# Mixing stage: statistics and inverse roots of four pairs of tiles at a time

### Which function is being tuned?

```python
def _layernorm(x, axis=-1, eps=1e-05):
    m = jnp.mean(x, axis=axis, keepdims=True)
    v = jnp.var(x, axis=axis, keepdims=True)
    return (x - m) / jnp.sqrt(v + eps)
...
# _L0_ffn_ref: the end of the first mixture
routed = jnp.zeros_like(xf).at[tok_ids].add(y)
return (routed + shared).reshape(b, s, h)
...
# _L1_attn_ref: the start of the second attention
nx = _layer_norm(x)
h = nx @ expand
q = h[..., :QK_DIM]
k = h[..., QK_DIM:2 * QK_DIM]
linear = h[..., 2 * QK_DIM:2 * QK_DIM + EXPAND_DIM]
pre_gelu = h[..., 2 * QK_DIM + EXPAND_DIM:]
gated = linear * jax.nn.gelu(pre_gelu, approximate=False)
...
h = h + _L0_ffn_ref(_layernorm(h, axis=-1), ...)
h = h + _L1_attn_ref(_layernorm(h, axis=-1), ...)
```

### What does the change do?

The first 56 tiles, 28 pairs, are treated in seven batches of four pairs: in the first of four turns DVE takes the statistics of all eight tiles and POOL raises 16 values per row to the power in one instruction. The 13 pairs after them remain batches of one. The buffers of the statistics and inverse roots grow to four pairs, in two copies as before, and a copy is written again only when the batch that used it is normalised. The constant -1/2 gets a wider tile, set at the start of the stage. The diff without its declarations of tiles and semaphores:

```diff
+    MOST = 4
+    EARLY = FIRST // 2 // MOST * MOST
+    BATCHES = [(a, MOST) for a in range(0, EARLY, MOST)] + [(a, 1) for a in range(EARLY, PAIRS)]
+    BATCH_OF = {a + o: (b, o) for b, (a, count) in enumerate(BATCHES) for o in range(count)}
...
+        def batch(turn):
+
+            a = pair(turn, SUM)
+            b, o = BATCH_OF[a] if a is not None else (None, None)
+            return b if o == 0 else None
+
+        def normalised(b):
+
+            return 2 * (BATCHES[b - 2][0] + BATCHES[b - 2][1]) if b >= 2 else 0
...
             @block.gpsimd
             def _(pool):
+                pool.memset(half[:], -0.5).then_inc(s_half, 1)
+                pool.wait_ge(s_half, 1)
                 pool.memset(w_qk[:], 0.0).then_inc(s_wqk, 1)
...
-                    a = pair(n, SUM)
-                    if a is not None:
-                        pool.wait_ge(s_veps, 2 * a + 2)
-                        wait(pool, s_line, 2 * (a - 1))
-                        wait(pool, s_nx, 2 * (a - 1))
-                        pool.tensor_tensor(rstd[a % 2][:].rearrange("p k t -> p (k t)"), veps[a % 2][:].rearrange("p k t -> p (k t)"),
-                                           g.minus_half[:], ALU.pow).then_inc(s_rstd, 1)
+                    b = batch(n)
+                    if b is not None:
+                        count = BATCHES[b][1]
+                        pool.wait_ge(s_veps, 2 * b + 2)
+                        wait(pool, s_line, normalised(b))
+                        wait(pool, s_nx, normalised(b))
+                        pool.tensor_tensor(rstd[b % 2][:, 0:count].rearrange("p c k t -> p (c k t)"), veps[b % 2][:, 0:count].rearrange("p c k t -> p (c k t)"),
+                                           half[:, 0:4 * count], ALU.pow).then_inc(s_rstd, 1)
...
                     a = pair(n, NORM)
                     if a is not None:
-                        first, second = rstd[a % 2][:, 0, :], rstd[a % 2][:, 1, :]
-                        dve.wait_ge(s_rstd, a + 1)
+                        b, o = BATCH_OF[a]
+                        first, second = rstd[b % 2][:, o, 0, :], rstd[b % 2][:, o, 1, :]
+                        mean = mv[b % 2][:, 2 * o:2 * o + 2, 0]
+                        dve.wait_ge(s_rstd, b + 1)
                         wait(dve, s_turned, a - 1)
                         for t in range(2):
-                            nc.vector.tensor_scalar(nx[a % 2][:, t, :], r.h[:, 2 * a + t, :], mv[a % 2][:, t, 0:1], second[:, t:t + 1],
+                            nc.vector.tensor_scalar(nx[a % 2][:, t, :], r.h[:, 2 * a + t, :], mean[:, t:t + 1], second[:, t:t + 1],
                                                     ALU.subtract, ALU.mult).then_inc(s_nx, 1)
                         wait(dve, s_hx, 2 * (a - 1))
                         nc.vector.tensor_scalar(scale[a % 2][:], first, 1.0, None, ALU.add).then_inc(s_line, 1)
-                        nc.vector.scalar_tensor_tensor(bias[a % 2][:], mv[a % 2][:, :, 0], -1.0, first, ALU.mult, ALU.mult).then_inc(s_line, 1)
+                        nc.vector.scalar_tensor_tensor(bias[a % 2][:], mean, -1.0, first, ALU.mult, ALU.mult).then_inc(s_line, 1)
                     for u in arrived(n - 1):
                         tile = FETCHED[u]
                         dve.wait_ge(s_got[u % S], 16 * K * (u // S + 1))
@@ -2098,21 +2119,25 @@
                             hh = r.h[0:tile.rows, tile.n, :]
                             nc.vector.scalar_tensor_tensor(hh, got[u % S][0:tile.rows, k, :], r.top[0:tile.rows, tile.n, k:k + 1], hh,
                                                            ALU.mult, ALU.add).then_inc(s_add, 1)
-                    a = pair(n, SUM)
-                    if a is not None:
-                        if 2 * a + 1 >= FIRST:
-                            dve.wait_ge(s_add, K * (2 * a + 2 - FIRST))
+                    b = batch(n)
+                    if b is not None:
+                        a, count = BATCHES[b]
+                        end = 2 * (a + count)
+                        if end > FIRST:
+                            dve.wait_ge(s_add, K * (end - FIRST))
                         wait(dve, s_mv, 2 * a)
-                        for t in range(2):
+                        for t in range(2 * count):
                             nc.vector.bn_stats(stats[:, t, :], r.h[:, 2 * a + t, :]).then_inc(s_stats, 1)
-                        dve.wait_ge(s_stats, 2 * a + 2)
-                        for t in range(2):
-                            nc.vector.bn_aggr(mv[a % 2][:, t, :], stats[:, t, :]).then_inc(s_mv, 1)
-                        dve.wait_ge(s_mv, 2 * a + 2)
-                        wait(dve, s_rstd, a - 1)
-                        var = mv[a % 2][:, :, 1]
-                        nc.vector.tensor_scalar(veps[a % 2][:, 0, :], var, EPS, None, ALU.add).then_inc(s_veps, 1)
-                        nc.vector.tensor_scalar(veps[a % 2][:, 1, :], var, 1.0 + EPS, EPS * EPS, ALU.mult, ALU.add).then_inc(s_veps, 1)
+                        dve.wait_ge(s_stats, end)
+                        wait(dve, s_rstd, b - 1)
+                        wait(dve, s_line, normalised(b))
+                        wait(dve, s_nx, normalised(b))
+                        for t in range(2 * count):
+                            nc.vector.bn_aggr(mv[b % 2][:, t, :], stats[:, t, :]).then_inc(s_mv, 1)
+                        dve.wait_ge(s_mv, end)
+                        var = mv[b % 2][:, 0:2 * count, 1].rearrange("p (c t) -> p c t", t=2)
+                        nc.vector.tensor_scalar(veps[b % 2][:, 0:count, 0, :], var, EPS, None, ALU.add).then_inc(s_veps, 1)
+                        nc.vector.tensor_scalar(veps[b % 2][:, 0:count, 1, :], var, 1.0 + EPS, EPS * EPS, ALU.mult, ALU.add).then_inc(s_veps, 1)
                     a = pair(n, UP)
                     if a is not None:
                         dve.wait_ge(s_gelu, a + 1)
```

More of the change, by code:

```diff
@@ L1943, in mix0 @@
         got = [ph.sb(f"got{j}", [128, K, D]) for j in range(S)]
[L1944 to L1947, removed]
+        stats = ph.sb("stats", [128, 2 * MOST, 6])
+        mv = [ph.sb(f"mv{j}", [128, 2 * MOST, 2]) for j in range(2)]
+        veps = [ph.sb(f"veps{j}", [128, MOST, 2, 2]) for j in range(2)]
+        rstd = [ph.sb(f"rstd{j}", [128, MOST, 2, 2]) for j in range(2)]
+        half = ph.sb("minus_half", [128, 4 * MOST])
         scale = [ph.sb(f"scale{j}", [128, 2]) for j in range(2)]
@@ L1963, in mix0 @@
         s_hx_out, s_qk_out, s_g_out = ([ph.sem(f"{n}_out{j}") for j in range(2)] for n in ("hx", "qk", "gated"))
+        s_half = ph.sem("half_set")
         s_got = g.got0_last
```

### Where does the old version spend its time?

The page is one execution under the profiler, slowest core; times in us unless marked ns, Lnnn a source line. Parts: engine busy times, 40 slices in busy tenths (PEclk is TensorE's granted clock), DMA queues, the critical chain, the costliest instruction groups (busy, mean ns, idle before and its releaser), DMA issues. The chain is left out here.

```text
span 3104.9 us, 58524 instructions
## 1 busy us (share of the span) xinstructions
PE 2567.7 (83%) x16150; PEld 1930.6 (62%) x16150; DVE 1943.9 (63%) x6247; ACT 1278.2 (41%) x2639; POOL 1731.6 (56%) x1909
## 2 busy tenths in 40 slices
PE   5877888888777189999999999946666989949998
PEld 5663444555444078789999998822223978846665
DVE  4766777887766225565788778855554545634554
ACT  1222555555555044344444444422224545522222
POOL 4770177777771177713777577778883007842332
PEclk9996888887887599999999999977778999979999
DMA  6875566677662687755666666533332332332221
GB/s 193 253 241 98 103 152 147 150 178 174 145 163 77 150 272 191 213 158 151 181 181 180 168 180 181 164 87 99 98 103 75 110 97 79 91 67 65 64 62 40
DMA packets 570982, 433.16 MB, mean 140 GB/s; under 512 B 118882, under 2 KB 530481, under 8 KB 569648
## 3 DMA queue, kind: packets, MB, share of 16 engines
q1 hardware_dynamic: 371992, 247.66, 30.9%
q0 software_dynamic: 51584, 101.15, 12.1%
q10 hardware_dynamic: 147096, 80.61, 9.2%
HBM read 235.12 MB, written 194.74 MB: 138 GB/s over the span
## 5 line engine op out<-in xcount | busy, mean ns | idle before, releaser
L1916 POOL DMA_INDIRECT weights_ring<-ys,ffn_pos x448 | 442.3, 987 | 261.8 <-issue 129.6
L597 POOL DMA_INDIRECT xs<-front_rows,front_rpos x448 | 434.4, 970 | 268.1 <-issue 135.7
L798 DVE TENSOR_REDUCE front_negmax<-front_psN 108x1 f32<-108x324 f32 x768 | 328.8, 485 | 154.8 <-PE front_psN L649 151.9
L1685 PE MATMUL exp_psH<-weights_experts,exp_xT 128*128 x1688 | 408.6, 386 | 5.6 <-DVE exp_hid L1852 4.2
L1685 PEld LDWEIGHTS exp_psH<-weights_experts,exp_xT 128*128 128x128 f32 x1688 | 309.2, 193 | 43.8 <-issue 9.5
L724 ACT ACTIVATE front_probs<-front_psS 108x972 f32<-108x972 f32 x256 | 250.7, 979 | 167.6 <-PE front_psS L627 162.4
L1852 DVE TENSOR_TENSOR exp_hid<-exp_hid,exp_psH 128x512 f32<-128x512 f32 x211 | 144.4, 685 | 228.6 <-ACT exp_hid L1737 222.3
L1903 POOL DMA_INDIRECT xs<-weights_ring,ffn_pos x208 | 202.2, 972 | 105.1 <-issue 66.2
L649 PE MATMUL front_psN<-front_k_stack,front_q_stack 96*108 96x324 bf16 x768 | 202.0, 366 | 67.5 <-DVE front_context L837 31.5
L2020 POOL DMA_INDIRECT mix_got<-ys,ffn_pos x208 | 203.3, 977 | 59.2 <-issue 56.4
L1701 PE MATMUL exp_psY<-weights_experts,exp_hidT 128*128 x1688 | 225.6, 277 | 2.4 <-DVE exp_hidT L1857 1.7
(11 more groups left out here) (293 smaller groups left out, 5503.8 us busy)
## 6 DMA issues: line engine op xcount, KB each, us to landing
exp_x<-xs SPq DMA_DIRECT2D x844, 64.0 KB
ys<-exp_y ACTq DMA_DIRECT2D x211, 256.0 KB
emb_patches<-in_patches SPq DMA_DIRECT2D x32, 588.0 KB, 6.2
front_q_stack<-q_scratch SPq DMA_DIRECT2D x192, 81.0 KB
front_k_stack<-k_scratch SPq DMA_DIRECT2D x192, 81.0 KB
weights_experts<-in_exp ACTq DMA_DIRECT2D x8, 1536.0 KB, 8.3
exp_x<-xs SPq DMA_DIRECT2D x92, 130.0 KB, 2.1
v_scratch<-emb_v SPq DMA_DIRECT2D x32, 324.0 KB
```

What stands on the lines that cost most here:

```text
L597: pool.indirect_dma_start(d["xs0"][tile.group], bass.IndirectOffsetOnAxis(ap=rpos[j][0:tile.rows, k:k + 1], axis=0), rows[j][0:tile.rows, ...
L798: nc.vector.tensor_reduce(negmax[score % 2][:, t, k:k + 1], psN[0:R, t, 0:TOK], AX.X, ALU.max, negate=True).then_inc(s_max, 1)
L1685: mm = nc.tensor.matmul(psH[a % 2][:, b // 2, (b % 2) * 2 * I:(b % 2 + 1) * 2 * I], xT[a % 2][:, b * 128:(b + 1) * 128], w[:, bass.ds(at[b ...
L1916: pool.indirect_dma_start(got[u % S][0:tile.rows, k, :], None, d["ys0"][t], bass.IndirectOffsetOnAxis(ap=r.pos[0:tile.rows, tile.n, k:k + ...
```

### What were the times without the change?

| | before |
|---|---|
| time, median of 3 (lowest to highest) | 3101.07 us (3096.81 to 3106.52) |
| profiled execution's own time | 3106.65 us |
| its span | 3104.9 us |
| PE, DVE, ACT, POOL busy | 2567.7, 1943.9, 1278.2, 1731.6 us |
| mean granted PE clock | 0.891 |
| first and last start of the power on POOL (L2027) | 2055.3 and 2362.1 us |

### What was expected?

GpSimd was taken to set the mixing stage's pace: 8 to 9 us saved on powers, less 3 to 4 us of waits for epsilons, gives 5 us less, 3096 us, with a range of 3082 to 3109 us.

### What happened to the run time?

About level: a run takes 0.3% less time than it did.

| | before | after |
|---|---|---|
| median of 20 executions (lowest to highest) | 3102.73 us (3094.14 to 3108.14) | 3093.07 us (3081.64 to 3109.09) |
| ratio of the times, 95% interval | | 0.997 (0.9958 to 0.9983) |
| span of the profiled execution | 3104.9 us | 3107.3 us |

The median fell by 9.7 us; by the interval it is 5.3 to 13.0 us. The profiled execution of the changed kernel was its slowest (3109.09 us), so its span says nothing about the gain: it reached the mixing stage 3.5 us later than the one before (2052.1 against 2048.6 us, in code that is the same) and needed 3.3 us more behind it. The stage itself has to be compared.

The account below looks back on a forecast made before the run.

Parts of the forecast that it names:

- GpSimd sets the pace: Mixing stage: GpSimd's gathers with their idle time and its powers, 305 us together, make up about the whole stage.
- The price of the wide power: On GpSimd, seven 16-value powers at 2.9 us (20.5 us) replace 28 narrow ones (29.2 us); GpSimd gains 8 to 9 us.
- VectorE's batch of statistics makes GpSimd wait: GpSimd waits for epsilons in some of the seven batch turns, 0.5 us on average, 3 to 4 us in all.
- the extra work of a batch on VectorE: Six more statistics at 0.28 us and the aggregates come ahead of a batch's epsilons, some 2.5 us together.
- The other side, 3121 us: GpSimd stands about 3 us in all seven batches, roots cost 4.2 us, stage grows 20 us; slower by over 0.3%: 0.13.
- Decoupling: VectorE no longer waits for a root in three turns of four, so it does not lose otherwise; no separate gain counted.
- The sum: GpSimd's gain of 8 to 9 us less 3 to 4 us of waits: 5 us less, 3096 us.

Follow-up runs that it names:

- second comparison: The changed kernel again, unaltered, in 6 executions against 23 of the kernel before, run beside the follow-up kernels: 3089.36 us, ratio 0.9956 (0.9939 to 0.9972).

### Why was the prediction right, and where its sum was short?

The main cause: the mixing stage runs at GpSimd's pace, and the change takes 8.7 us of powers off GpSimd (42.8 to 34.1 us), of which 3.3 us in one trace and 1.7 us in another come back as GpSimd's waits for VectorE, so that 5.4 and 7.0 us are left. In the traces the stage, counted from GpSimd's first copy of expand's columns to the first instruction of the next stage, became 6.3 us shorter (328.9 to 322.6 us, means of three and of two traces), and the stretch from its first gather to its last 6.8 us (303.2 to 296.4 us). The median time fell from 3102.73 to 3093.07 us, where 3096 us had been forecast.

- **GpSimd sets the pace.** The prediction added GpSimd's gathers and powers up to about the whole stage. That was right, and is shown by giving GpSimd more and less work. Against the 296.4 us over which the gathers run with the change, the power cut to 4 values (13.3 us less work) gave 284.5 us, 11.9 less; single powers with the statistics still taken four pairs at once (8.6 us more work) gave 304.7 us, 8.3 more; the wide power done twice (20.6 us more) gave 314.3 us, 17.9 more. So 0.87 to 0.97 of each microsecond on GpSimd arrives in the length of the gathers. The times have the same order, 3080.18, 3099.93 and 3111.92 us against 3093.07 and 3089.36 us of the changed kernel in its two series, but with few executions and two medians to compare with they settle the sizes only to some 4 us.
- **The price of the wide power.** It was drawn as a line through the powers of 3 and of 4 values, 0.4 us and 0.16 us a value, so 2.9 us for 16. It took 2.94 us, though the line was carried twelve values on from two points one value apart. That is why the change is small: 28 narrow powers hold the same 112 values as 7 wide ones, and only 21 times the base of 0.41 us, 8.7 us, is saved. Had the wide power cost no more than the narrow one, the stage would have been 12 to 13 us shorter again, as the kernel with the power cut to 4 values shows (gathers of 284.5 against 296.4 us, a stage of 309.2 against 322.6 us).
- **VectorE's batch of statistics makes GpSimd wait.** The mechanism was right: 0.72 to 1.30 us ahead of three of the seven batches in one trace of the changed kernel, 0.52 and 1.19 us ahead of two in the other. The size was somewhat large: 3 to 4 us were forecast, and the traces have 3.3 and 1.7 us. The term behind it that was mis-sized is the extra work of a batch on VectorE, put at 2.5 us. Eight statistics and eight aggregates took 1.64 + 0.64 = 2.28 us, where two and two took 0.48 + 0.25 = 0.73 us, so a batch adds 1.55 us. Means of single instructions had been multiplied (0.28 us a statistic), while eight statistics in a row took 1.64 us, 0.21 us each: their durations overlap. That the smaller term is what made the waits shorter is likely, but no run tested it.
- **The other side, 3121 us,** needed a wide power of 4.2 us and a wait of 3 us in every batch. Neither came: the power took 2.94 us, and the longest wait of a batch in the two traces was 1.3 us.
- **Decoupling.** The prediction let VectorE wait for no root in three turns of four. It did wait less often: 18 and 14 times in the two traces with the change, 28, 24 and 26 times in the three before (32.4 and 37.9 us in all against 39.7 to 44.5 us). Nothing of this is seen in the stage: its 6.3 us are what GpSimd saves less what GpSimd waits (5.4 and 7.0 us). Taking the statistics early gives nothing by itself: with early statistics and single powers the stage took 330.9 us (327.9 to 330.9 us before), and the time was 0.9993 (0.9982 to 1.0004) of the time before. That kernel does not test the waits alone, for VectorE waited there 32 times again (46.1 us).
- **The sum.** Five us were forecast, and the stage gained 6.3 us: the powers were priced rightly, and the waits were put somewhat high. The medians differ by more, 9.7 us (5.3 to 13.0 us by the interval), and by 13.0 us (8.7 to 18.9 us) in a second comparison, 3089.36 against 3102.34 us. So 3 to 7 us of the gain in time are not explained by the stage, and no term of the prediction holds them. What supports the sum is the stage, more than the time: a range of 3082 to 3109 us takes in no gain as well and is a weak test of it. A gain of over 0.3%, which the first comparison just reaches (0.31%), had been given a chance of 0.25.
- **What is left open.** The rest was looked for outside the stage and not found: the stage was reached at 2048.6, 2038.8 and 2035.8 us before and at 2052.1 and 2042.0 us with the change, and from its end to the end of the execution it took 728.4, 728.9 and 728.6 us before and 731.7 and 728.4 us with it. Five traces that differ by such amounts from one execution to the next cannot settle it. One lead remains: within the 20 executions of the changed kernel the time went with the mean granted TensorE clock, as a share of full speed (0.896 in the fastest, 3081.64 us, 0.887 in the slowest, 3109.09 us), and that clock was on average 0.892 in these 20, 0.890 in the 6 of the second comparison and 0.889 in 23 of the kernel before. Whether the clock makes the rest or only goes with it is not shown, and the second comparison, with the larger gain, had the smaller difference of clock.

### What carries over to other kernels?

Before batching small instructions, split their price into a base and a part per value, from two widths that the profile already has: batching saves only the base. Here, where 0.63 of the 1.04 us of a narrow power were its part per value, four times the width cost nearly three times the time. Find the engine whose busy time and issue time add up to the stage, and count only what the change takes off that engine; here nothing was seen of the waits that vanished on VectorE. A batch also gathers its inputs' work into one turn on the engine that feeds it, and that burst is where part of the gain goes back, 1.7 to 3.3 of 8.7 us here.

### What did the runs show of the hardware that was not expected?

A power on GpSimd cost 0.158 us for each value of a row ((2.938 - 1.044) / 12), on a base of 0.41 us. The power of 3 values, on tiles of 108 rows, took 0.888 us, and this line, drawn on tiles of 128 rows, gives 0.885 us; the 20 rows made no difference that can be seen. An addition on the same engine cost far less, as this group of the kernel before shows (by line and shape, over the whole span):

```profile
L358 POOL TENSOR_TENSOR h_front<-h_front,emb_beta 108x384 f32<-108x384 f32 x32 | 31.8, 994 | 0.0
```

That is at most 2.6 ns a value (994 / 384), some sixty times less than the power. The Trainium skill, "GPSIMD Engine Reference", section 3.1, gives 4497 ns for an fp32 addition of two tensors with 2048 values, which is 2.2 ns a value. The row above lies near that. By that price, as an estimate, 16 values would take 0.04 us, while the power of 16 values took 2.94 us.

The time to reach the stage, in code that is the same in all eight traces, ran from 2033.4 us (power cut to 4 values) to 2052.1 us (first trace of the changed kernel), three times what the change moves in the stage. The spans of a single trace of each kernel could therefore not have shown the gain; the length of the stage, which differed by up to 3.0 us between traces of one kernel, and above all that of the gathers, 0.7 us before and 1.6 us with the change, could.
